# Transformer layer with eight experts on one core: plain row writes through a partial table in place of row adds, tiles of two halves, and first matrices brought by transfer

### What does this kernel compute?

```python
# x: 16 images -> h: 16 sequences of 1 + 1024 tokens, 256 wide (16,400 tokens), float32
h = concat([cls_tok, patches(x + pos) @ dense_w + dense_b], axis=1)
h = h + retention(layernorm(h))        # rope, decay 0.96875 ** (n - m), no softmax
t = layernorm(h)
probs = softmax(t @ router_w.T)        # 8 experts
rw, re = top_k(probs, 2); rw = rw / rw.sum(-1)
y = t
for e in range(8):
    g = gelu(t @ w1[e] + b1[e])        # 256 x 256
    y = y + combine[:, e] * (g @ w2[e] + b2[e])
return h + y                           # per token: h + t, and two experts' shares
```

### What was edited?

Each token's two experts are put in order of their number. Records go to one of two sets of lists: the lists of lower experts, which are worked through first (36 tiles), and those of higher experts (36 tiles). A tile now consists of two halves of 256 records, each with an expert of its own. For a lower expert's tile, ScalarE makes the residual h + t of each record from its normed row, mean and deviation (the record carries them), VectorE adds the share of the expert's output, and GpSimd writes the rows with a plain indirect write into a table `partial`, at the place of the token's record in the higher list. For a higher expert's tile, SP loads the partial rows (contiguous), VectorE adds the share, and GpSimd writes the finished rows to the output. The stores of h + t in the first stage are gone. The first matrix of each half comes to its fixed buffer by a transfer from SBUF to SBUF that SP issues (two of 512 KB a tile), where ScalarE copied it before. The scaling of rows moves from ScalarE to VectorE.

```diff
-AT_SHARE, AT_ROW = D, D + E
-REGION = TOKENS + W
-DUMMY = E
-NX = (2 * TOKENS + E * (W - 1)) // W
+AT_SHARE, AT_ROW, AT_PARTNER, AT_KEEP, AT_MEAN = D, D + 2, D + 3, D + 4, D + 5
+HALF = W // 2
+HC = HALF // P
+REGION = TOKENS + HALF
+MOST = -(-TOKENS // HALF)
 STEPS = 4
-NX = -(-NX // STEPS) * STEPS
-MIN_X = -(-2 * TOKENS // W)
-MOST = -(-TOKENS // W)
+KIND = (TOKENS + (E - 1) * (HALF - 1)) // HALF
+KIND = -(-KIND // (2 * STEPS)) * 2 * STEPS
+NA = KIND // 2
+SPARE = KIND - -(-TOKENS // HALF)
+LISTS = E - 1
+assert SPARE == LISTS
+START_A = LISTS * REGION + SPARE * HALF
+NX = 2 * NA
+TURNS = NX // STEPS
 SCATTERS = 16 * 2 * TILES
-ADDS = 16 * TILES
-OPENED = 16
+WRITES = 16 * TILES
...
-
-            def store_r(i, j):
-
-                sp.wait_ge(r_done, both(i, j))
-                sp.dma_start(out[bass.ds(i * (S + 1) + 1 + j * W, W)].rearrange("(c p) n -> p c n", p=P),
-                             r_sb[:, j, :, :]).then_inc(r_stored[j], 16)
...
-                if lives(i, j, -1):
-                    store_r(image(i, j, -1), parity(j, -1))
+                if is_last(i, j, -1):
+                    sp.wait_ge(o_mm, 2 * NB)
+                    for n in range(2):
+                        experts.load_w1(sp, 0, n)
...
+            def end(m, e, most):
+
+                return nc.values_load(end_of[0:1, m * E + e:m * E + e + 1], engines=[sp.engine], min_val=0,
+                                      max_val=most - HALF)
+
+            sp.wait_ge(table, 2)
+            for e in range(LISTS):
+                sp.dma_start(records[bass.ds(end(0, e, 2 * START_A), HALF)],
+                             pads[(2 * LISTS + e) * HALF:(2 * LISTS + e + 1) * HALF]).then_inc(pads_stored, 16)
+            for e in range(LISTS):
+                last = end(1, e + 1, START_A)
+                sp.dma_start(records[bass.ds(last, HALF)], pads[e * HALF:(e + 1) * HALF]).then_inc(pads_stored, 16)
+                sp.dma_start(partial[bass.ds(last, HALF)], pads[e * HALF:(e + 1) * HALF, 0:D]).then_inc(pads_stored, 16)
...
-            def residual(i, j):
-
-                wait(act, r_stored[j], 16 * i)
-                if isinstance(i, int) and i == j == 0:
-
-                    act.wait_ge(cls_stored, 16)
-                for c in range(TILES):
-                    ins = act.activation(r_sb[:, j, c, :], h1[:, c, 0:D], ACT.Identity, bias=shift[:, c:c + 1],
-                                         scale=keep[:, c:c + 1])
-                ins.then_inc(r_done, 1)
...
+            def keep_residual(tiles, turn_no, j):
+
+
+                T = slice(0, tiles)
+                dve.reciprocal(deviation[:, T], rstd[1][:, T]).then_inc(kept, 1)
+                dve.tensor_copy(rec[:, j, T, AT_MEAN:AT_MEAN + 1], moments[1][:, T, 0:1])
+                dve.wait_ge(kept, 2 * turn_no + 1)
+                dve.tensor_scalar(rec[:, j, T, AT_KEEP:AT_KEEP + 1], deviation[:, T].unsqueeze(2), 1.0, None, ALU.add)\
+                    .then_inc(kept, 1)
...
+                dve.tensor_copy(rec[:, j, :, AT_PARTNER:AT_PARTNER + 1].bitcast(U32), minef[:, 1, :].unsqueeze(2))\
+                    .then_inc(place_steps, 1)
...
+        half = TURNS // 2
         for j in range(STEPS):
-            turn(0, j)
-        with eng.Fori(1, NX // STEPS - 1) as i:
+            turn(0, j, False)
+        with eng.Fori(1, half - 1) as i:
             for j in range(STEPS):
-                turn(i, j)
+                turn(i, j, False)
+        for i in (half - 1, half):
+            for j in range(STEPS):
+                turn(i, j, i == half)
+        with eng.Fori(half + 1, TURNS - 1) as i:
+            for j in range(STEPS):
+                turn(i, j, True)
         for j in range(STEPS):
-            turn(NX // STEPS - 1, j)
-
-    def load(sp, i, j):
+            turn(TURNS - 1, j, True)
...
+    def load(sp, i, j, second=False):
 
         wait(sp, t_mm, 2 * own(i, j, -STEPS))
         wait(sp, share_here, own(i, j, -STEPS))
-        first = nc.values_load(record_of[0:1, bass.ds(STEPS * i + j, 1)], engines=[sp.engine], min_val=0,
-                               max_val=E * REGION + (NX - 1) * W)
-        sp.dma_start(x_in[:, j, :, :], records[bass.ds(first, W)].rearrange("(p c) n -> p c n", p=P))\
-            .then_inc(x_loaded[j], 16)
+        if lives(i, j, -STEPS) and not is_second(*at(i, j, -STEPS), second):
+            wait(sp, residual_done, own(i, j, -STEPS))
+        sp.sem_inc(apart, 1)
+        for h in range(2):
+            first = record(sp, i, j, h, 2 * START_A)
+            sp.dma_start(x_in[:, j, halves(h), :], records[bass.ds(first, HALF)].rearrange("(p c) n -> p c n", p=P))\
+                .then_inc(x_loaded[j], 16)
+
+    def load_w1(sp, i, j):
+
+        o = j % 2
+        if isinstance(i, int) and i == 0:
+            sp.wait_ge(w_lo_done, E)
+        wait(sp, h_mm, 2 * own(i, j, -2))
+        sp.sem_inc(apart, 1)
+        for h in range(2):
+            e = expert(sp, i, j, h)
+            sp.dma_start(w1_sb[:, o, h, :].bitcast(F32),
+                         every[:, 0, bass.ds(e, 1), :].rearrange("p a n -> p (a n)").bitcast(F32))\
+                .then_inc(w1_loaded[o], 16)
+
+    def load_partial(sp, i, j):
+
+
+        wait(sp, y_done, own(i, j, -STEPS))
+        sp.sem_inc(apart, 1)
+        due = nc.values_load(due_of[0:1, bass.ds(STEPS * i + j - NA, 1)], engines=[sp.engine], min_val=2 * FIRST,
+                             max_val=KIND)
+        sp.wait_ge(first_landed, due)
+        sp.sem_inc(apart, 1)
+        for h in range(2):
+            first = record(sp, i, j, h, START_A)
+            sp.dma_start(begun_with[:, j, halves(h), :], partial[bass.ds(first, HALF)].rearrange("(p c) n -> p c n", p=P))\
+                .then_inc(partial_loaded[j], 16)
...
     def sync(sp):
+        def turn(i, j, second):
+            if isinstance(i, int) and i == TURNS // 2 - 1 and j == 0:
+                sp.wait_ge(table_ready, 5)
+                sp.wait_ge(pads_stored, 16 * (3 + 3 * LISTS))
+            if lives(i, j, STEPS):
+                load(sp, *at(i, j, STEPS), second)
+            if isinstance(i, int) and i == 0 and j == STEPS - 1:
+                sp.wait_ge(table_ready, 2)
+                sp.wait_ge(pads_stored, 16 * (3 + LISTS))
+                for s, count in arrivals:
+                    sp.wait_ge(s, count)
+            if lives(i, j, 2):
+                load_w1(sp, *at(i, j, 2))
+            if lives(i, j, 2) and is_second(*at(i, j, 2), second):
+                load_partial(sp, *at(i, j, 2))
+
+        schedule(sp, turn)
         for j in range(STEPS):
-            load(sp, 1, j)
-        sp.wait_ge(table_ready, 2)
-        for s, count in arrivals:
-            sp.wait_ge(s, count)
-        with sp.Fori(1, NX // STEPS - 1) as i:
-            for j in range(STEPS):
-                load(sp, i + 1, j)
-        for j in range(STEPS):
-            sp.wait_ge(added[j], OPENED + ADDS * (NX // STEPS))
+            sp.wait_ge(written[j], WRITES * TURNS)
...
             o = j % 2
-            pe.wait_ge(w1_here, own(i, j))
+            pe.wait_ge(w1_loaded[o], 16 * own(i, j) + 16 * (1 - o))
             pe.wait_ge(x_hi_done, 2 * own(i, j))
             pe.wait_ge(x_lo_done, 2 * own(i, j))
 
             wait(pe, g_lo_done, 2 * own(i, j, -2))
-            w = w1_sb[:, o, :].rearrange("p (h k n) -> p h k n", h=2, k=KC)
             for f in range(KC):
-                n = 0
-                for k in range(KC):
-                    for h, x in ((1, x_hi), (0, x_lo), (0, x_hi)):
-                        mm = pe.matmul(hidden(j)[:, f, :], w[:, h, k, f * P:(f + 1) * P], x[:, o, k, :],
-                                       start=(n == 0), stop=(n == 3 * KC - 1))
-                        n += 1
+                for half in range(2):
+                    w = w1_sb[:, o, half, :].rearrange("p (h k n) -> p h k n", h=2, k=KC)
+                    rows = slice(half * HALF, half * HALF + HALF)
+                    n = 0
+                    for k in range(KC):
+                        for h, x in ((1, x_hi), (0, x_lo), (0, x_hi)):
+                            mm = pe.matmul(hidden(j)[:, f, rows], w[:, h, k, f * P:(f + 1) * P], x[:, o, k, rows],
+                                           start=(n == 0), stop=(n == 3 * KC - 1))
+                            n += 1
                 mm.then_inc(h_mm, 1)
...
-        def take_w1(i, j):
-
-            e = expert(act, i, j)
-            wait(act, h_mm, 2 * own(i, j, -2))
-            act.sem_inc(apart, 1)
-            act.activation(w1_sb[:, j % 2, :], every[:, bass.ds(e, 1), 0:SIDE].rearrange("p a n -> p (a n)")
-                           .bitcast(F32), ACT.Copy).then_inc(w1_here, 1)
-
         def gelu(i, j):
 
 
-            e = expert(act, i, j)
-            for f in range(KC):
-                act.wait_ge(h_mm, 2 * own(i, j, -1) + f + 1)
-                act.activation(hidden(j)[:, f, :], hidden(j)[:, f, :], ACT.Gelu,
```

(145 more changed lines are left out.)

413 lines of the change are left out of this document (183 added, 230 removed).

### Where does the old version spend its time?

The page is one execution under the profiler, slowest core; times in us unless marked ns, Lnnn a source line. Parts: engine busy times, 40 slices in busy tenths (PEclk is TensorE's granted clock), DMA queues, the critical chain, the costliest instruction groups (busy, mean ns, idle before and its releaser), DMA issues. The chain is left out here.

```text
span 1443.4 us, 28770 instructions
## 1 busy us (share of the span) xinstructions
PE 1299.3 (90%) x8082; PEld 1139.8 (79%) x8083; DVE 1052.1 (73%) x2994; ACT 729.9 (51%) x1401; POOL 972.5 (67%) x817
## 2 busy tenths in 40 slices
PE   6899999999999999999999967989989899989991
PEld 5688888888888888888888856878877788877781
DVE  3688989989898998989898997555555555555551
ACT  1233334242423324242433355878878787878771
POOL 1236656666665756666665664868888888888887
PEclk9899999999999999999999977999999999999995
DMA  4712313122231313122231246778888888888875
GB/s 168 273 45 72 111 62 118 60 97 83 75 104 64 116 60 111 69 86 94 74 107 64 97 166 219 142 128 147 147 147 145 140 145 146 148 147 148 145 106 64
DMA packets 99542, 167.41 MB, mean 116 GB/s; under 512 B 15488, under 2 KB 75696, under 8 KB 99120
## 3 DMA queue, kind: packets, MB, share of 16 engines
q0 software_dynamic: 53952, 73.47, 27.6%
q1 hardware_dynamic: 45552, 93.47, 21.0%
HBM read 67.13 MB, written 99.77 MB: 116 GB/s over the span
## 5 line engine op out<-in xcount | busy, mean ns | idle before, releaser
L1728 POOL DMA_INDIRECT out<-raw,row_of x288 | 447.5, 1554 | 111.2 <-issue 67.2
L1383 POOL DMA_INDIRECT records<-rec,place_of x256 | 270.0, 1055 | 114.9 <-issue 70.7
L1579 PE MATMUL pair<-every,g_hi 128*128 x1152 | 231.4, 293 | 52.9 <-DVE y_full L1685 51.8
L1579 PEld LDWEIGHTS pair<-every,g_hi 128*128 128x128 f32 x1152 | 188.4, 196 | 79.9 <-issue 79.6
L778 ACT ACTIVATE kt_sb<-pair,key_scale 128x256 f32<-128x256 f32 x128 | 50.2, 474 | 380.1 <-PE pair L557 380.1
L1560 PE MATMUL pair<-x_hi,w_sb 128*128 128x512 f32 x576 | 198.4, 405 | 5.6 <-issue 5.6
L1676 DVE TENSOR_TENSOR g_lo<-pair,g_hi 128x512 fp32r<-128x512 f32 x144 | 92.7, 686 | 129.5 <-ACT g_hi L1623 129.5
L1579 PE MATMUL pair<-every,g_lo 128*128 x576 | 166.0, 288 | 0.0
L1632 ACT ACTIVATE raw<-y_full,share 128x256 f32<-128x256 f32 x288 | 123.0, 497 | 58.4 <-DVE y_full L1685 58.0
L1685 DVE TENSOR_TENSOR y_full<-pair,b_sb 128x512 f32<-128x512 f32 x144 | 92.8, 686 | 59.9 <-issue 54.2
L590 PE MATMUL pair<-z_sb,q_sb 128*128 128x264 f32 x512 | 134.8, 386 | 0.0
(11 more groups left out here) (221 smaller groups left out, 3148.3 us busy)
## 6 DMA issues: line engine op xcount, KB each, us to landing
x_in<-records SPq DMA_DIRECT2D x72, 544.0 KB, 4.6
x_sb<-x_fm SPq DMA_DIRECT2D x32, 512.0 KB, 4.0
out<-r_sb SPq DMA_DIRECT2D x32, 512.0 KB, 3.5
records<-pad SPq DMA_DIRECT2D x15, 544.0 KB, 4.7
out<-raw,row_of POOLq DMA_INDIRECT x288
records<-rec,place_of POOLq DMA_INDIRECT x258, 2.5
raw<-w SPq DMA_DIRECT2D x16, 256.0 KB, 5.6
rope_sb<-rope SPq DMA_DIRECT2D x1, 2048.0 KB, 8.2
```

The costliest lines, as they stand in the source:

```text
L1383: pool.indirect_dma_start(records, bass.IndirectOffsetOnAxis(ap=place_of[:, j, n, c:c + 1], axis=0), rec[:, j, c, :], None).then_inc(scatt ...
L1579: mm = pe.matmul(dst, x[:, o, k, c * P:(c + 1) * P], w, start=(n == 0), stop=(n == 3 * KC - 1))
L1728: pool.indirect_dma_start(out, bass.IndirectOffsetOnAxis(ap=row_of[:, j, c:c + 1], axis=0), y_sb[:, j, c, :], None, compute_op=ALU.add).th ...
```

### How fast was the old version?

| what | value |
| --- | --- |
| time, median of 3 runs | 1445.42 us (1442.09 to 1445.49) |
| profiled execution | 1445.21 us, span 1443.4 us, granted clock 0.973 on the mean |
| PE busy, 100 to 500 us (first stage) | 387.28 of 400.00 us |
| DMA share, 100 to 850 us | about 0.25, 89 GB/s |
| first row add of the second stage issued | at 895.17 us |
| 1100 to 1300 us (second stage): row adds on POOL | 108, that is 27 tiles; 167.8 us busy, 32.9 us idle |
| same stretch: PE, ACT, DVE busy per 100 us | 91, 80, 54 us |
| same stretch: PE waiting on the bias addition (L1685) | 17.8 us |
| same stretch: DMA share | 0.83, 146 GB/s |

### What was predicted before the run?

The matrix chain and traffic were to bound the second stage: 7.6 us a tile for the first 36 tiles, 7.8 for the others, 21 us more, less some 10 us given back. Forecast 1455 us, between 1418 and 1486.

### Did it help?

The edit cost 8.5% of the run time.

The kernel with the change takes 1565.39 us (median of 4 runs, 1564.57 to 1568.79) against 1443.76 us for the kernel before in the same comparison: ratio 1.0848, 95% interval 1.0822 to 1.0874. It is slower by 122 us. The profiled execution has a span of 1567.0 us, 123.6 us above that of before, and a mean granted clock of 0.954.

The account below looks back on a forecast made before the run.

Parts of the forecast that it names:

- a plain write frees GpSimd: Second stage: GpSimd falls from 7.4 to about 5.4 us a tile with plain indirect writes of 1.06 us, no longer setting the pace.
- traffic would price the second half: Last 36 tiles: added matrices and partial rows need about 8.2 us a tile, perhaps 7.5; 7.8 us expected.
- the matrices behind the residual make 15.4 us for two tiles: First 36 tiles: product, gelu, residual, SP's issue and matrix transfer form a chain, 7.7 us a tile; 7.6 us expected.
- an early start gives back time: Dropped stores, an early start and shorter last writes together give back some 10 us.
- The way that the time could have ended lower: Second stage: if transfers overlap better than their rates say, TensorE sets 6.93 us a tile, 36 us less, about 1409 us.

### Why the prediction had the direction right and the size wrong

The prediction took the plain write to free GpSimd, priced the first 36 tiles by a chain through the matrices (7.6 us a tile) and the others by traffic (7.8 us), and let the start give some time back: 1455 us, 11 us slower. The kernel took 1565.39 us. The tiles took 8.97 and 9.28 us, that is about 49 and 53 us more in the two halves, and the start cost 12.6 us. The direction was luck in part: it hung on 11 us, in a sum that missed ten times as much.

**The main cause, as measured.** The change took away GpSimd's 7.4 us a tile, but left the second stage three serial chains of small steps, each of which holds a tile at 8.1 to 9.4 us while TensorE's own turn is about 7 us. First, SP's program: in the second half six transfers and seven register loads a tile, with no wait in it, at 9.28 us a tile. Second, the order of SP's queue: the first matrices are issued behind a record load that waits for ScalarE's residual, and TensorE waits for them. Third, VectorE's turn: the scaling comes last, so the next bias addition and TensorE's second product stand behind it. With the partial rows issued by ScalarE, the matrices issued ahead of the records and the scaling put behind the bias addition, and every byte still moved, the kernel took 1445.55 us against 1443.83 us before (ratio 1.0005, 0.999 to 1.0019): the loss of 122 us is these chains, and not the added bytes by themselves.

**They hide one another.** Removing one gave 32 us (partial rows), 22 us (matrices first) or 10 us (scaling early). The partial rows moved together with the early scaling gave 50 us, together with the matrices first 43 us by the median (38 to 67 us in four runs). All three gave 120 us, so that the last one put in was worth 70 us (matrices first) or 76 us (early scaling; 53 to 82 us by single runs). The small gains are rough: moving the partial rows changes no program in the first half but for its last two tiles, and yet that half took 8.97 and 8.74 us a tile without and with it, and 8.69 and 8.19 us where the matrices came first. Not tried: the matrices first and the scaling early, with the partial rows still issued by SP; so it is not shown that moving them is needed beside the other two. Where chains stand side by side, the gain of undoing one is only the distance to the next, and no single share of the 122 us can be given to each.

**That a plain write frees GpSimd: right.** It was priced at 1.06 us and took 0.96 us, and GpSimd was then busy for only 86 of 200 us in the first half and 80 of 200 in the second.

**That traffic would price the second half (7.5 to 8.2 us a tile by bytes, hence 7.8): wrong.** This is the step that failed. It measured 9.28 us, and what set it was SP's program. With the matrices' transfers cut from 1 MB to 64 KB a tile, and every instruction kept, the second half still took 8.35 us with SP waiting for nothing; with all bytes and the three edits it took 7.34 us. With the partial rows issued by ScalarE, and the same bytes, it took 8.48 us and SP waited again. The rates themselves held (327 GB/s for plain transfers against the 314 forecast). What was missing from the sum was the time that SP needs to issue: 4.2 us of register loads, 2.5 us of transfers and 2.0 us between them, a tile. The kernel before gave no warning of a full SP: there it had one load a tile and waited 158.4 of 200 us.

**That the matrices behind the residual make 15.4 us for two tiles, 7.7 each, in the first half: the mechanism right, two terms mis-sized, and a second chain left out.** From one first product to the one two tiles on, 17.77 us were measured where the sum had 15.4 (and the forecast then took 7.6 us a tile): product 3.1 us (2.9 in the sum), gelu and high halves 3.3 (2.4), the residual 2.0 (1.7), SP's issuing 4.8 (about 1), the transfers 4.5 (7.4), and 0.1 to start. SP's step was the term that failed: behind the residual it has two register loads and two record transfers, then two more loads and the matrix transfers. The transfers were priced 2.9 us too high, which hid most of that. That this chain counts is shown by turning SP's order round with the other two edits in place: 1515.48 to 1445.55 us.

VectorE's chain has no term in the sum; VectorE was busy for only 54 of 100 us in the kernel before. Its scaling came every 17.9 us for two tiles, the same pace, so that undoing either chain alone gave little. With the matrices issued early it held 8.1 to 8.7 us a tile, and putting the scaling earlier as well brought the first half to 7.57.

**That an early start gives back time: wrong.** The first write came 12.6 us later. SP issues 21 padding transfers first, and TensorE waits 15.5 us for the third tile's matrices. With the matrices copied by ScalarE the first write came at 891.80 us, 16 us sooner.

**The clock.** The prediction took TensorE's 6.93 us a tile from a stretch at a granted clock of 1.00 and had no term for a lower one. In the changed kernel its stretches behind waits were granted 0.66 of it (0.54 at the lowest of those read, 1132 to 1137 us), and a second product took 4.75 us in place of 2.89. With the three edits the granted clock was 1.00 in a stretch of either half. What the clock cost by itself was not separated from the waits.

**The way that the time could have ended lower (TensorE at 6.93 us a tile, 1409 us)** was not reached by any run. With the chains gone a tile took 7.34 us in the second half, and the DMA engines were 99% busy there at 352 GB/s. Whether that holds it there was not tried; in the first half they were 86% busy at the same pace (7.3 us a tile from 1000 to 1160 us). Also untried: in the changed kernel TensorE loads the expert's number only after its wait for VectorE, and its second product began 1.00 us after the bias addition ended.

### What carries over to other kernels?

Price an engine that only issues transfers like any other: count its register loads (here 0.55 to 0.8 us each in the chain) and transfers (0.36 to 0.51 us each) a turn, before counting bytes, and look whether what it issues first waits for something that the rest does not need. When a bound is lifted, write out every engine's turn in order, with its waits, not its busy time: VectorE, one of the next bounds here, had been busy for 54 of 100 us, and SP had been waiting for 158.4 of 200. When undoing one suspect gives little, undo the suspects together before calling them innocent.

### What did the runs show that was not expected?

Moving two transfers and three register loads a tile of the second half from SP's queue to ScalarE's changed no byte and took 0.80 us a tile off that half. The Trainium skill says it in "DMA: Bandwidth & Descriptors", Rules for kernel authors: spreading transfers over issuing engines does not help bandwidth, "it only saves sequencer issue time". The runs agree: the saving came where SP had no wait left. SBUF to SBUF transfers of 4 KB rows shared the same 16 engines with everything else, up to 352 GB/s together. And a register load is no small thing on an engine's path: VectorE's two loads of an expert's number, one ahead of each half's bias addition, were 6.8 to 8.8% of the chain that ended last where its turn set the pace.
